# Layer norms, routing and port hand-over of a fused state-space kernel, rearranged

### What is the reference?

```python
xz = x @ W_in + b_in                      # x is layer-normed, without weights
xh, z = jnp.split(xz, 2, axis=-1)
xh = silu(causal depthwise conv of xh with 4 taps, + conv_b)
B = (xh @ W_x + b_x)[..., 16:]
delta = softplus(xh @ W_dt + b_dt)
h[t] = exp(delta[t] * A) * h[t-1] + delta[t] * B[t] * xh[t]   # for each of 16 states
y = (h.sum(states) + xh * D) * silu(z)
x = x + y @ W_out + b_out
# experts: probs = softmax(layernorm(x) @ router_w.T); one expert for each token,
# its place by a running count; rows scattered into slots of the experts
```

### What does the change do?

It moves the input norm statistics of all groups ahead of the first scan and makes the inverse roots with a logarithm and an exponential on ScalarE; the norm ahead of the routing has its root there too (`prs`), and GpSimd keeps the two multiplications. Two intermediate results of the routing, ex and sc, lie in PSUM, in the bank of the logits. The correction of the first columns becomes a small TensorE matmul that adds to the convolution's PSUM tile. `hand_over` makes GpSimd wait, before the step that stands four behind, until VectorE's products from SBUF (dw0, dw1, oh, idx) are done. The side tables have other steps, the input loads no longer wait for each other, and what ScalarE does with the weights comes later.

```diff
-        PE_SIDE = {0: "xh0", 1: "xh2", 2: "y1a", 3: "z1", 5: "xh1", 6: "y1b", 7: "z3", 9: "xh3", 10: "z2", 11: "z0 out0", 12: "out1", 13: "uD0",
-                   14: "dt0", 15: "dt1", 17: "nt0", 20: "dt2", 22: "b0 b1 nt1", 24: "pt1", 25: "pt0", 26: "lg", 27: "dt3", 28: "y0a", 30: "cum uD1",
-                   31: "y0b"}
-        ACT_SIDE = {1: "nn1", 3: "nn0 ue0", 5: "ue2", 6: "c1a", 7: "ze1", 8: "ue1", 9: "c1b", 10: "ze3", 12: "nn3", 13: "ue3", 14: "ze2", 15: "ze0",
-                    16: "us zsilu", 17: "nn2", 19: "de0 de1", 20: "se0", 21: "xn0", 22: "sl0", 23: "pn3 pn2 de2", 24: "pn1 be0", 25: "be1",
-                    26: "xn1 pn0", 27: "px1", 28: "px0", 31: "ex de3 se1 sl1 c0a c0b"}
-        DVE_SIDE = {0: "yz1", 7: "nst", 15: "edge res0", 16: "res1", 17: "pst", 18: "yz0", 23: "dw0", 30: "lm", 31: "oh dw1 idx"}
-        POOL_SIDE = {0: "sc0 sc6", 3: "sc2", 10: "sc4", 14: "sc3 sc1", 17: "ppow", 20: "sc7 sc5", 21: "npow"}
-        FIRST_BANK = "xh0 y1a xh1 y1b z2 out0 dt0 nt0 dt2 b0 nt1 pt1 lg y0a cum y0b".split()
-        PARTS = {"nst": "nst_s nst", "npow": "npow_v npow_r npow_m npow", "us": "u0 u1", "dw0": "delta0 w0", "dw1": "delta1 w1",
-                 "pst": "pst_s pst", "ppow": "ppow_v ppow_r ppow_m ppow", "lm": "mx lm", "oh": "sm pr eq ms oh incl carry",
+        PE_SIDE = {0: "xh0", 1: "y1b", 2: "xh1", 4: "z0 y1a", 6: "z1", 9: "xh2", 10: "z2 z3", 12: "xh3 out1", 13: "out0", 14: "uD0", 15: "nt0 dt1",
+                   16: "dt0", 19: "b1", 20: "dt2 b0", 22: "nt1", 23: "pt1", 24: "dt3", 25: "pt0", 26: "lg", 28: "uD1 cum", 31: "y0a y0b"}
+        ACT_SIDE = {3: "ue0 c1b", 5: "ue1", 7: "c1a", 8: "nn2", 9: "ze1", 10: "nn1 ze0", 11: "ue2", 12: "ze2", 14: "ze3 nn0", 15: "nn3", 16: "ue3",
+                    17: "us zsilu", 19: "xn0 prs", 20: "de0", 21: "de1", 22: "se0 sl0 be1", 23: "pn1 pn2", 24: "be0 de2", 25: "pn3", 26: "px1 xn1",
+                    27: "pn0", 28: "px0", 29: "de3", 31: "ex se1 sl1 c0a c0b"}
+        DVE_SIDE = {0: "yz1", 16: "res1", 17: "res0 pst", 18: "yz0", 23: "dw0", 30: "lm", 31: "oh dw1 idx"}
+        POOL_SIDE = {0: "sc2", 1: "sc0", 8: "sc3", 13: "sc1", 14: "sc7", 15: "sc4", 16: "sc5", 20: "ppow sc6"}
+        FIRST_BANK = "y1b z0 z2 xh3 out0 dt1 b0 pt1 dt3 cum y0a".split()
+        PARTS = {"us": "u0 u1", "dw0": "delta0 w0", "dw1": "delta1 w1",
+                 "pst": "pst_s pst", "prs": "prs_l prs", "ppow": "ppow_m ppow", "lm": "mx lm", "oh": "sm pr eq ms oh incl carry",
                  "idx": "oc rank base kept lost srow sidx gw"}
 
         def in_order(side):
             return [n for slot in sorted(side) for n in side[slot].split()]
 
         PE_START = "nt0 nt1 | xh0 xh1 xh2 xh3 b0 b1 dt0 dt1 nt0 nt1 dt2 dt3"
-        ACT_START = "nn0 nn1 nn2 nn3 xn0 xn1 | ue0 ue1 ue2 ue3 us be0 be1 de0 de1 se0 sl0 nn0 nn1 nn2 nn3 xn0 xn1"
-        DVE_START = "nst | nst | edge dw0 nst"
-        POOL_START = "npow | npow | npow"
+        ACT_START = "nn0 nn1 xn0 nn2 nn3 xn1 | ue0 ue1 ue2 ue3 us be0 be1 de0 de1 se0 sl0 nn0 nn1 nn2 nn3 xn0 xn1"
+        DVE_START = "dw0"
...
         def bank(name):
             return pJ[name not in FIRST_BANK][:, :]
+        def routed(name, part):
...
             sp.dma_start(biasf, P["bias3"]).then_inc(s_w, 16)
             sp.dma_start(rt_w[:, :], P["router_wT"]).then_inc(s_w, 16)
-            with sp.Fori(1, G) as g:
-                sp.wait_ge(s_x, 16 * g)
-                sp.dma_start(xres[:, bass.ds(g * KT, KT), :], tiles(x)[:, bass.ds(g * KT, KT), :]).then_inc(s_x, 16)
+            for g in range(1, G):
+                sp.dma_start(xres[:, g * KT:(g + 1) * KT, :], tiles(x)[:, g * KT:(g + 1) * KT, :]).then_inc(s_x[g], 16)
 
...
             pool.memset(chain[:, :, 0:1], 0.0).then_inc(s_cst, 1)
 
+            SBUF_PAIRS = {"dw0": (PRE_DVE, "w0"), "dw1": (PRE_DVE, "w1"), "oh": (POST_DVE, "carry"), "idx": (POST_DVE, "gw")}
+            def hand_over(g, i):
+                for slot in DVE_SIDE:
+                    for name in DVE_SIDE[slot].split():
+                        p = g.off - (slot + NM) // NS
+                        if name in SBUF_PAIRS and (slot + NM) % NS == i and p >= 0 and 0 <= p + AHEAD[name] < G:
+                            S, part = SBUF_PAIRS[name]
+                            pool.wait_ge(S.sem, S.upto(Group(p + AHEAD[name]), part))
             def main(g, i):
                 h, n = i // N, state_at(i)
+                hand_over(g, i)
                 if i % N == 0:
                     pool.wait_ge(PRE_DVE.sem, PRE_DVE.upto(g, f"w{h}"))
                 if n % 2 == 0:
...
                 pool.tensor_tensor(dB[i % NM][:, :], wu[g.par][:, h, :], brep[n // 2 % NR][:, n % 2, :], ALU.mult).then_inc(m_mul, 1)
 
...
-            def powers(S, q, name, m, ve, rs, mr_, nm):
-                own = lambda part: pool.wait_ge(S.sem, S.upto(q, name + part))
-                done = lambda i: i.then_inc(S.sem, 1)
-                done(pool.tensor_tensor(ve[:, :], m[:, :, 1], epsc[:, :], ALU.add))
-                own("_v")
-                done(pool.tensor_tensor(rs[:, :], ve[:, :], half, ALU.pow))
-                own("_r")
-                done(pool.tensor_tensor(mr_[:, :], m[:, :, 0], rs[:, :], ALU.mult))
-                own("_m")
-                done(pool.tensor_tensor(nm[:, :], mr_[:, :], negs[:, :], ALU.mult))
+            pool.wait_ge(s_nst, 2)
+            pool.tensor_tensor(nmean[:, 0:KT], mv[:, 0:KT, 0], negs[:, 0:KT], ALU.mult).then_inc(s_nmr, 1)
+            pool.wait_ge(s_nrs, 2)
+            pool.wait_ge(s_nmr, 1)
+            pool.tensor_tensor(nmr[:, 0:KT], nmean[:, 0:KT], rstd[:, 0:KT], ALU.mult).then_inc(s_nmr, 1)
+            pool.wait_ge(s_nst, 2 * G)
+            pool.tensor_tensor(nmean[:, KT:TILES], mv[:, KT:TILES, 0], negs[:, KT:TILES], ALU.mult).then_inc(s_nmr, 1)
+            pool.wait_ge(s_nrs, 4)
+            pool.wait_ge(s_nmr, 3)
+            pool.tensor_tensor(nmr[:, KT:TILES], nmean[:, KT:TILES], rstd[:, KT:TILES], ALU.mult).then_inc(s_nmr, 1)
 
             def side(q, name):
-                if name == "npow":
-                    pool.wait_ge(NRM_DVE.sem, NRM_DVE.upto(q, "nst"))
-                    if q.least(1):
-                        for i in range(4):
-                            pool.wait_ge(NRM_ACT.sem, NRM_ACT.upto(q - 1, f"nn{i}"))
-                    powers(NRM_POOL, q, name, mv, veps, rstd, mr, nmr)
                 if name == "ppow":
                     pool.wait_ge(POST_DVE.sem, POST_DVE.upto(q, "pst"))
                     if q.least(1):
+                        pool.wait_ge(POST_POOL.sem, POST_POOL.upto(q - 1, "ppow"))
                         for i in range(4):
                             pool.wait_ge(POST_ACT.sem, POST_ACT.upto(q - 1, f"pn{i}"))
-                    powers(POST_POOL, q, name, mv2, veps2, rstd2, mr2, nmr2)
+                    pool.tensor_tensor(nmean2[:, :], mv2[:, :, 0], negs[:, 0:KT], ALU.mult).then_inc(POST_POOL.sem, 1)
+                    pool.wait_ge(POST_POOL.sem, POST_POOL.upto(q, "ppow_m"))
+                    pool.wait_ge(POST_ACT.sem, POST_ACT.upto(q, "prs"))
+                    pool.tensor_tensor(nmr2[:, :], nmean2[:, :], rstd2[:, :], ALU.mult).then_inc(POST_POOL.sem, 1)
                 if name[:2] == "sc":
                     if not q.least(1):
                         pool.wait_ge(s_zero, 16 * (ZC + ZT))
...
         @block.scalar
         def _(act):
-            act.wait_ge(s_w, 16 * NW)
             act.preload_act_table_set("natural_log_exp_and_others")
-            act.activation(A[:, :], c_alog, ACT.Exp).then_inc(s_A, 1)
-            act.wait_ge(s_A, 1)
-            act.mul(A[:, :], A[:, :], -1.0)
-            act.wait_ge(s_ident, 1)
-            for h in range(NH):
-                last = act.activation(diagD[h][:, :], ident[:, :], ACT.Copy, scale=c_D(h))
-            last.then_inc(s_A, 1)
-            act.wait_ge(s_A, 2)
             act.wait_ge(s_cst, 2)
-            act.wait_ge(s_dA0, 1)
+            def inverse_root(a, b, S):
+                act.activation(lnv[:, a:b], mv[:, a:b, 1], ACT.Ln, bias=epsc[:, 0:1], scale=1.0).then_inc(S, 1)
+                act.wait_ge(S, 1 if a == 0 else 3)
+                act.activation(rstd[:, a:b], lnv[:, a:b], ACT.Exp, scale=-0.5, bias=0.0).then_inc(S, 1)
+            act.wait_ge(s_nst, 2)
+            inverse_root(0, KT, s_nrs)
+            def weights_ready():
+                act.wait_ge(s_w, 16 * NW)
+                act.activation(A[:, :], c_alog, ACT.Exp).then_inc(s_A, 1)
+                act.wait_ge(s_A, 1)
+                act.mul(A[:, :], A[:, :], -1.0)
+                act.wait_ge(s_ident, 1)
+                for h in range(NH):
+                    last = act.activation(diagD[h][:, :], ident[:, :], ACT.Copy, scale=c_D(h))
+                last.then_inc(s_A, 1)
+                act.wait_ge(s_A, 2)
+                act.wait_ge(s_dA0, 1)
+                act.preload_act_table_set("silu_and_others")
 
             def main(g, i):
                 h, n = i // N, state_at(i)
...
```

(123 more changed lines are left out.)

2 lines of the change are left out of this document (removed), and 4 rows, old and new, of the table AHEAD.

### What did one profiled run look like?

How to read it: one execution, slowest core, us unless ns; L and a number is a source line. 1 busy time by engine, 2 the same in 40 slices (tenths; PEclk the granted TensorE clock), 3 DMA queues, 4 the chain that set the end, 5 groups by cost and what they waited for, 6 DMA issues and landing times.

```text
span 1460.5 us, 19483 instructions
## 1 busy us (share of the span) xinstructions
PE 1159.3 (79%) x6544; PEld 856.2 (59%) x6544; DVE 1099.4 (75%) x1559; ACT 805.5 (55%) x1198; POOL 831.0 (57%) x551
## 2 busy tenths in 40 slices
PE   5687797977977869779677727999667898899887
PEld 2254565656655646467456616888556566576555
DVE  2499899999999989999999621222258888977881
ACT  2657585685774857757655413434235645545442
POOL 2498788998997989889889632444420201200000
PEclk9799898998998979989898858999858999999999
DMA  5585425135243341352343024666410100000000
GB/s 149 197 299 184 189 94 196 66 125 207 93 172 127 117 182 66 123 208 86 145 160 121 6 71 136 201 205 202 119 45 8 30 15 15 15 9 15 15 15 22
DMA packets 72862, 162.52 MB, mean 111 GB/s; under 512 B 7664, under 2 KB 51843, under 8 KB 60486
## 3 DMA queue, kind: packets, MB, share of 16 engines
q1 hardware_dynamic: 68230, 154.49, 31.1%
q0 software_dynamic: 4544, 6.93, 1.3%
HBM read 139.22 MB, written 24.59 MB: 112 GB/s over the span
## 4 chain that ended last, share of the span: by engine, by line
PE 31%; DVE 26%; POOL 16%; issue 12%; ACT 6%; DMA 6%; SPq 2%; POOLq 0%; DVEq 0%; ACTq 0%
DVE hs L1021 12%; POOL dB L668 11%; DMA xe<-slots_in 4%; PE pJ L1417 4%; PE pO L1578 3%; PE pE L1513 3%; PE pY L1353 2%; PE pD L1625 2%; PE pG L1610 2%; POOL slots_in L703 2%; DVE dl L1068 2%; DVE pv L1302 2%; POOL rstd L676 1%; PE pH L1505 1%; PE pY L1384 1%
## 5 line engine op out<-in xcount | busy, mean ns | idle before, releaser
L668 POOL TENSOR_TENSOR dB<-wu,brep 128x1024 f32<-128x1024 f32 x256 | 600.6, 2380 | 32.0 <-DVE hs L1021 30.9
L1021 DVE TENSOR_TENSOR_SCAN hs<-dA,dB 128x1024 f32<-128x1024 f32 x256 | 567.3, 2269 | 26.2 <-ACT dA L769 11.8
L769 ACT ACTIVATE dA<-dl,A 128x1022 f32<-128x1022 f32 x256 | 284.8, 1115 | 154.3 <-DVE hs L1021 152.8
L1353 PE MATMUL pY<-ident,hs 128*128 128x128 f32 x2048 | 278.6, 286 | 57.6 <-DVE yzT L1082 30.8
L1353 PEld LDWEIGHTS pY<-ident,hs 128*128 128x128 f32 x2048 | 246.8, 148 | 106.0 <-DVE hs L1021 38.8
L735 POOL TENSOR_TENSOR rsB<-veB,halfs 128x4 f32<-128x4 f32 x16 | 16.1, 1006 | 260.8 <-DVE nmB L1240 260.8
L718 POOL DMA_INDIRECT tok_out<-ye,tok x78 | 75.8, 972 | 101.5 <-DVE ye L1211 86.9
L1417 PE MATMUL pJ<-xnT,w_tap 128*128 128x512 f32 x256 | 119.3, 610 | 6.0 <-ACT zs L848 2.0
L900 ACT ACTIVATE he<-pH,we 128x256 f32<-128x256 f32 x156 | 68.3, 473 | 90.9 <-PE pH L1505 90.8
L703 POOL DMA_INDIRECT slots_in<-xn,sidx x64 | 64.0, 1001 | 69.0 <-DVE gwt L1147 50.0
L1578 PEld LDWEIGHTS pO<-ident,pv 128*128 128x128 f32 x576 | 73.9, 196 | 20.4 <-issue 12.3
(11 more groups left out here) (201 smaller groups left out, 1906.1 us busy)
## 6 DMA issues: line engine op xcount, KB each, us to landing
brep<-b_rows SPq DMA_DIRECT2D x96, 1024.0 KB, 5.0
we<-in_experts_dram SPq DMA_DIRECT2D x39, 578.0 KB, 3.9
slots_in<-xn SPq DMA_DIRECT2D x12, 516.0 KB, 8.2
xe<-slots_in SPq DMA_DIRECT2D x39, 129.0 KB
xres<-in_L_attn_x_dram SPq DMA_DIRECT2D x8, 512.0 KB, 4.0
tok_out<-xn SPq DMA_DIRECT2D x8, 512.0 KB, 7.4
gx<-tok_out SPq DMA_DIRECT2D x16, 256.0 KB, 2.9
out_dram<-xres SPq DMA_DIRECT2D x16, 256.0 KB, 2.3
```

The costliest lines, as they stand in the source:

```text
L668: pool.tensor_tensor(dB[i % NM][:, :], wu[g.par][:, h, :], brep[n // 2 % NR][:, n % 2, :], ALU.mult).then_inc(m_mul, 1)
L769: act.activation(dA[i % NA][:, :, 1:L], dl[g.par][:, h, :].rearrange("p (b t) -> p b t", b=SEQ)[:, :, 1:L], ACT.Exp, scale=A[:, N * h + n: ...
L1021: dve.tensor_tensor_scan(hs[i % NB][:, :], dA[i % NA][:, :, :].rearrange("p b t -> p (b t)"), dB[i % NM][:, :], 0.0, ALU.mult, ALU.add).th ...
L1353: last = pe.matmul(pY[:, k, :], hs[i % NB][:, k * 128:(k + 1) * 128], ident[:, :], is_transpose=True, start=(i % N == 0 and k % 4 == 0), s ...
```

### How fast was the old version?

| what | value |
|---|---|
| time, median of 3 runs | 1464.92 us (1463.86 to 1467.84) |
| time of the profiled execution, its span | 1462.4 us, 1460.5 us |
| VectorE (DVE) busy over the span | 1099.4 us, 75% |
| GpSimd (POOL) busy over the span | 831.0 us, 57% |
| TensorE (PE) busy over the span | 1159.3 us, 79% |
| ScalarE (ACT) busy over the span | 805.5 us, 55% |
| chain that ended last, by engine | PE 31%, DVE 26%, POOL 16%, issue 12%, ACT 6%, DMA 6% |
| chain, its two largest lines | DVE hs L1021 12%, POOL dB L668 11% |

### Did it help?

The kernel now needs 3.3% less time.

The changed kernel takes 1414.88 us (median of 4 runs, 1410.68 to 1421.77) against 1464.39 us before: ratio 0.9673, 95% interval 0.9647 to 0.9699. The profiled execution took 1421.77 us, the longest of the four, so the differences of the two traces (span 1460.5 to 1420.0 us, 40.5 us) are some 9 us smaller than that of the medians.

A forecast was written before the change was run, and what follows sets the result against it. VectorE was taken to pace the state-space stage; about 8.5 us less per group, partly lost to GpSimd's pauses, left 5.5 x 8 = 44 us, plus perhaps 3 at the start: 1418 us, between 1396 and 1442.

The forecast's parts named there:

- a group of 32 scans at about 91 us instead of 96.5: State-space stage: a group expected between VectorE's saving and GpSimd's pauses, about 91 us instead of 96.5, 5.5 x 8 = 44 us.
- 3 us at the start: Start of the kernel: norms no longer wait for all weights nor for GpSimd, perhaps 3 us gained.
- VectorE sets the pace in the loop: State-space stage, 350 to 447 us: VectorE busy 92.46 of 97 us, some 20 us per group being work other than scans.
- Handing over saves 2 x (2.81 - 1.22) = 3.2 us per group: Scan loop: delta operations averaging 2.81 us would take 1.22 with GpSimd idle, saving VectorE 3.2 us per group.
- If it lags, the products are already done, and it waits for nothing: Hand-over in the scan loop: a GpSimd behind VectorE would lose no time, unlike the estimated 8 us per group in step.
- The routing in PSUM, put at about 3 us per group: Routing in the scan loop: perhaps 1.6 us of VectorE saved on one operation, about as much on the comparison behind it.
- The statistics and the power operations: Scan loop, per group: input statistics leaving free 2.2 us of VectorE; power operations leaving take GpSimd from 88.95 to about 85.
- GpSimd's pauses, estimated at 8 us per group: Scan loop: GpSimd stands still during weight and routing products, 8 us per group if in step with VectorE, making 93 us.
- the fear that the lead of three buffers runs dry in each group: Scan loop: GpSimd's pauses never made up, a group some 98 us, the kernel about 1475 us; slower given 0.04.

### Why was the prediction right in its sum, and where its steps failed?

The prediction said 1418 us for a measured 1414.88, with a group of 32 scans at about 91 us instead of 96.5, 44 us in all, and 3 us at the start. The loop after has 722.8 us for 255 scan starts, so 32 take 90.7 us; by the same count the kernel before has 95.1. The loop gave 35.4 us and the start 3.4. That the total came so close is in part luck. The terms of the sum did not come out as they were named, and the medians differ by 49.5 us where the two traces differ by 40.5; no trace shows where the other 9 us lie. What follows the start of the last scan took between 631.2 and 640.1 us in the eight traced kernels.

The main cause has two parts. The first is that the norm work left the scan loop, the statistics on VectorE and the chains of small operations with a power on GpSimd. Without the hand-over the changed kernel takes 1437.3 us, 25 us less than before; with that work put back into the loop as dummies, operations whose results nothing reads, it takes 1464.4 us. The second is the hand-over, by which GpSimd stops until VectorE's operations with two inputs in SBUF are done: taking it alone out of the changed kernel costs 22.4 us, from 1414.9 to 1437.3 us. In the kernel before, the hand-over alone gains 12 us.

Point by point:

- **VectorE sets the pace in the loop: mostly right.** The changed kernel's VectorE is busy for over 96 us in each 100 us between 260 and 660 us. But part of that is waiting inside its operations, and a microsecond on it has no fixed price: 18 us of doubled statistics cost 7.8 us, largely because the delta addition (dl, the operation that the prediction calls the delta product) then took 14.3 us less.
- **"Handing over saves 2 x (2.81 - 1.22) = 3.2 us per group": the step that failed.** The delta addition got longer, 3.40 us on average against 2.65 before (60 to 780 us in each). The mean of 2.81 us was not what each of them pays: of its twelve, ten took 1.20 to 1.96 us and two took 9.7, and the second one of each group was free already, at 1.22. In the kernel before, in three groups, a chain of power operations followed GpSimd's product, and the addition got through behind that one product, in 1.94 to 1.96 us. The two that took 9.7 us stand in the last groups, where no chain follows. The change takes this chain out. Without the hand-over, GpSimd then goes on until its four buffers are full, and the first addition of each of five groups takes 8.6 us; with dummy chains put back it takes 2.1 us in three groups where a chain follows, and 10.3 and 10.4 in the last two, where none does. The hand-over ends this row after three products: one addition was issued 0.9 us after the row began and took 7.13 us. Its larger gain lies behind: the product that follows the addition (wu) and the routing wait less too. VectorE's excess, the time of its operations with two SBUF inputs beyond what they take free, falls from 59.9 to 34.8 us by the hand-over, of which 10.0 are the delta addition, 4.1 wu and 11.0 the routing. That is 25 us beside the 22.4 measured.
- **"If it lags, the products are already done, and it waits for nothing": wrong.** In the changed kernel GpSimd has three products left when the delta addition is issued; the addition waits for all three, and then GpSimd waits for VectorE, 2.43 us in the place read.
- **The routing in PSUM, put at about 3 us per group: worth about nothing.** One of its operations did fall from 1.94 to 0.21 us, yet putting them back into SBUF costs 3 us with the hand-over (1417.95 us) and 3 without (1440.53 against 1437.29), both within the spread of the runs. Without the hand-over the wait only moved to the next operation with two inputs in SBUF: with the routing in PSUM, the running count (incl) takes 2114 ns instead of 292. With the hand-over it was all but gone either way.
- **The statistics and the power operations: the mechanism right, the size too small.** The prediction gave the statistics 2.2 us of VectorE per group and used the power operations only to bound GpSimd. The dummies of both cost 27 us, where the statistics among them take 11.4: with them VectorE's scans wait 10.0 us for GpSimd's products in five places, where they wait for none without.
- **GpSimd's pauses, estimated at 8 us per group: about right, and nearly free.** GpSimd stands idle for 65.8 us ahead of its products between 60 and 780 us with the hand-over, and for 57.4 us without; ahead of its scatters it is 11.9 us with and 38.7 without. The pauses replace waits for VectorE that came anyway (4.69 us behind a row of four). So the fear that the lead of three buffers runs dry in each group did not come true: VectorE's scans waited once, for 2.6 us.

The Trainium skill, "SBUF — State Buffer", section "SBUF: two separate sides", says that VectorE and GpSimd share a port pair by an exclusive lock, which a VectorE operation with two SBUF inputs needs against a GpSimd operation that reads SBUF, and that whoever starts first keeps it for the whole instruction. The traces agree on who waits: operations with both inputs in SBUF do (the delta addition takes 1.22 us free and 3.40 on average), the scan with one input in PSUM never does (2253 to 2292 ns in 256). The long waits go further than one instruction: the addition that took 7.13 us waited 5.9 us, to the end of three GpSimd products.

What stays open: what the new steps in the tables and the edge matmul are worth by themselves, and how much of the 25 us is the norm work. In the traced pair, before and changed without the hand-over, 14.0 of 22.1 us lie in the loop, while the dummies make the loop 21.9 us longer, to 766.1 us against 758.2 before. So either the dummies, whose chains are slightly longer than those of before, cost more than the work that was taken out, or another part of the change costs some of it; no run tells the two apart.

### What carries over to other kernels?

When an operation is long only because it waits behind another engine, moving its operands away may just hand the wait to the next operation; add up the excess over free durations across all of them before counting a gain. Read such a wait one by one and not by its mean: here two of twelve made up most of it, and the change took out the small operations behind which others had got through. An engine that would soon wait for buffers can be made to pause at almost no cost while the other one runs the operations that it would hold up; the trace shows this as idle time that only changes its releaser. And the work of a loop is priced by doubling it: here 18 us on the busiest engine were worth 7.8.

### What did the runs show of the hardware that was not expected?

A VectorE operation with two inputs in SBUF can be held up behind a whole row of GpSimd products that follow each other without a pause: 7.4 us behind a row of four (8.60 us against 1.22 free) and 5.9 us behind a row of three, until GpSimd stopped. It is not always so. In the kernel before, such operations also came through behind a single product (VectorE first, then GpSimd):

```profile
511.38 1.94 DVE L1068 TENSOR_TENSOR dl<-dl,wu 128x1024 f32<-128x1024 f32 x1
...
537.54 2.36 DVE L1117 SCALAR_TENSOR_TENSOR sc<-ex,w 128x64 f32<-128x64 f32 x1
```
```profile
509.88 2.36 POOL L668 TENSOR_TENSOR dB<-wu,brep 128x1024 f32<-128x1024 f32 x1
512.18 1.20 POOL L674 TENSOR_TENSOR veps<-mv,epsc 128x8 f32<-128x8 f32 x1
...
516.64 25.48 POOL L668 TENSOR_TENSOR dB<-wu,brep 128x1024 f32<-128x1024 f32 x11
...
596.00 0.21 POOL L674 TENSOR_TENSOR veps<-mv,epsc 128x8 f32<-128x8 f32 x1
```

The routing operation sc ends at 539.90, inside a row of eleven products that runs to 542.12. The delta addition ends at 513.32, behind one product, and the small GpSimd operation that follows that product takes 1.20 us there against 0.21 at 596.00: now GpSimd waits. Its products can get longer in the same way, to 3.34 us at most with a median of 2.36 in the kernel before. What decides between one product and a whole row is not shown. Small operations wait too: without the hand-over a count over 64 elements waited 1.8 us on average (2114 against 291 ns), and with the dummies an addition of 8 elements took 1166 ns on average against 171.
